# Expert lows, bias parts and variance plus epsilon on GpSimd, index arithmetic in pieces

## The diff under test

The low parts of the expert weights, the bf16 parts of the biases, and the variance plus epsilon with the negated mean of the layer norms move from VectorE to GpSimd. On GpSimd the lows of batch b-1 come after the normalised rows of batch b+1, and the bias parts after them in batches 1 and 2; the last batch's lows stand in the feed-forward stage. GpSimd's loop over batches is unrolled. The index arithmetic stays on VectorE, in three pieces, one each in batches 1, 2 and 3 between the low parts of the attention output and the key features. The constants rank_w are written at the start.

```diff
-        ve = sb("ve", [P, 2 * NB * T])
-        nm = sb("nm", [P, 2 * NB * T])
+        ve_cur = sb("ve_cur", [P, T])
+        part_st = sb("part_st", [P, 512])
         st2 = sb("st2", [P, T, 6])
-        mv2 = sb("mv2", [P, T, 2])
+        mv2 = sb("mv2", [P, NB * T, 2])
...
-                dve.tensor_scalar(ve[:, T * b:T * b + T], mv1[:, T * b:T * b + T, 1], LN_EPS, None, ALU.add)\
-                   .then_inc(ve_ready, 1)
-                dve.tensor_scalar(nm[:, T * b:T * b + T], mv1[:, T * b:T * b + T, 0], -1.0, None, ALU.mult)\
-                   .then_inc(ve_ready, 1)
-
-            def bf16_parts(whole, dst, m1, m2, count):
-
-
-                for n, m in enumerate((m1, m2)):
-                    dve.tensor_copy(dst, whole).then_inc(parts, 1)
-                    dve.wait_ge(parts, count + 2 * n + 1)
-                    dve.scalar_tensor_tensor(whole, dst, m, whole, ALU.mult, ALU.add).then_inc(parts, 1)
-                    dve.wait_ge(parts, count + 2 * n + 2)
-                dve.tensor_copy(dst, whole).then_inc(parts, 1)
...
+            for e in range(E):
+                dve.memset(rank_w[:, :, e], float(E - e)).then_inc(rank_ready, 1)
...
-            def shared_biases():
-                dve.tensor_copy(ident_bf[:], ident_sb[:]).then_inc(bf_consts, 1)
-                dve.tensor_copy(ones3[:], pm_sb[:, 0:1].to_broadcast([P, P])).then_inc(bf_consts, 1)
-                dve.wait_ge(in_moe, 64)
-                bf16_parts(row2(R_SB, 2 * H + D), bias3[:], pm_sb[:, 1:2], pm_sb[:, 2:3], 0)
-
-            def expert_biases():
-                bf16_parts(eb_st[:], eb3p[:], pm_sb[0:3 * E, 3:4], pm_sb[0:3 * E, 4:5], 5)
...
             def x1_stats(b):
                 dve.wait_ge(x1_ready, 2 * b + 2)
                 dve.sem_inc(held, 1)
-                stats(lambda t: x1[:, b * T + t, :], st2, mv2, T, st2_ready, mv2_ready, b + 1, True)
-                rows = bass.ds(b * T + NB * T, T)
-                dve.tensor_scalar(ve[:, rows], mv2[:, :, 1], LN_EPS, None, ALU.add).then_inc(ve_ready, 1)
-                dve.tensor_scalar(nm[:, rows], mv2[:, :, 0], -1.0, None, ALU.mult).then_inc(ve_ready, 1)
-                dve.wait_ge(ve_ready, 2 * b + 2 * NB + 2)
+                stats(lambda t: x1[:, b * T + t, :], st2, mv2[:, T * b:T * b + T, :], T, st2_ready, mv2_ready, b + 1, True)
+
+            def index_part(n):
+
+                size = (NB, S)[n]
+                dve.wait_ge(in_idx, 16)
+                v, neg = idf[:, n, :], idf[:, 2 + n, :]
+                link(idx_step, dve.tensor_copy(v, idx_i[:, n, :]))
+                link(idx_step, dve.tensor_scalar(neg, v, 0.0, float(size), ALU.is_lt, ALU.mult))
+                link(idx_step, dve.tensor_tensor(v, v, neg, ALU.add))
+                link(idx_step, dve.tensor_scalar(neg, v, 0.0, None, ALU.is_ge))
+                link(idx_step, dve.scalar_tensor_tensor(idf[:, 4 + n, :], v, float(size - 1), neg, ALU.is_le, ALU.mult))
+                link(idx_step, dve.tensor_scalar(v, v, 0.0, float(size - 1), ALU.max, ALU.min))
 
             def index_rows():
 
-
-                dve.wait_ge(in_idx, 16)
-                for n, size in ((0, NB), (1, S)):
-                    v, neg = idf[:, n, :], idf[:, 2 + n, :]
-                    link(idx_step, dve.tensor_copy(v, idx_i[:, n, :]))
-                    link(idx_step, dve.tensor_scalar(neg, v, 0.0, float(size), ALU.is_lt, ALU.mult))
-                    link(idx_step, dve.tensor_tensor(v, v, neg, ALU.add))
-                    link(idx_step, dve.tensor_scalar(neg, v, 0.0, None, ALU.is_ge))
-                    link(idx_step, dve.scalar_tensor_tensor(idf[:, 4 + n, :], v, float(size - 1), neg, ALU.is_le, ALU.mult))
-                    link(idx_step, dve.tensor_scalar(v, v, 0.0, float(size - 1), ALU.max, ALU.min))
...
-
-                for e in range(E):
-                    dve.memset(rank_w[:, :, e], float(E - e)).then_inc(rank_ready, 1)
...
@@ -1061,6 +1036,12 @@
                 else:
                     normalise(b - 1, 1)
                     output_lo(b - 1)
+                if b == 1:
+                    index_part(0)
+                elif b == 2:
+                    index_part(1)
+                elif b == 3:
+                    index_rows()
                 key_relu(b, 1, (2, 3))
...
-                for n in range(ECB):
-                    dve.wait_ge(ew_hi, b * ECB + n + 1)
-                    low(ew2[1][:, b * ECB + n, :], ew_st[:, n, :], ew2[0][:, b * ECB + n, :], ew_lo)
                 if b == 0:
                     x_stats(3)
-                elif b == 1:
-                    index_rows()
-                elif b == 2:
-                    shared_biases()
-                else:
-                    expert_biases()
...
             def norm_prepare(n):
 
-                pool.wait_ge(ve_ready, 2 * n + 2)
-                pool.sem_inc(pool_held, 1)
-                rows = bass.ds(n * T, T)
-                pool.tensor_tensor(rs_cur[:], ve[:, rows], neg_half[:, 0:T], ALU.pow).then_inc(cur_ready, 1)
-                pool.tensor_tensor(nm_cur[:], nm[:, rows], ones_sb[:, 0:T], ALU.mult).then_inc(cur_ready, 1)
+                if n < NB:
+                    pool.wait_ge(mv1_ready, n + 1)
+                    mv = mv1[:, n * T:n * T + T, :]
+                else:
+                    pool.wait_ge(mv2_ready, n - NB + 1)
+                    mv = mv2[:, (n - NB) * T:(n - NB) * T + T, :]
+                pool.tensor_scalar(ve_cur[:], mv[:, :, 1], LN_EPS, 1.0, ALU.add, ALU.mult).then_inc(ve_ready, 1)
+                pool.wait_ge(ve_ready, n + 1)
+                pool.tensor_tensor(rs_cur[:], ve_cur[:], neg_half[:, 0:T], ALU.pow).then_inc(cur_ready, 1)
+                pool.tensor_scalar(nm_cur[:], mv[:, :, 0], -1.0, 0.0, ALU.mult, ALU.add).then_inc(cur_ready, 1)
...
+            def expert_lo(b):
+
+                pool.wait_ge(ew_hi, ECB * b + ECB)
+                for n in range(ECB):
+                    pool.tensor_tensor(ew2[1][:, b * ECB + n, :], ew_st[:, n, :], ew2[0][:, b * ECB + n, :].bitcast(F32),
+                                       ALU.subtract).then_inc(ew_lo, 1)
+
+            def bias_parts(whole, dst, st, m1, m2, count):
+
+
+                for n, m in enumerate((m1, m2)):
+                    pool.tensor_copy(dst, whole).then_inc(parts, 1)
+                    pool.wait_ge(parts, count + 2 * n + 1)
+                    pool.tensor_scalar(st, dst, m, 0.0, ALU.mult, ALU.add).then_inc(part_step, 1)
+                    pool.wait_ge(part_step, 2 * (count // 5) + n + 1)
+                    pool.tensor_tensor(whole, whole, st, ALU.add).then_inc(parts, 1)
+                    pool.wait_ge(parts, count + 2 * n + 2)
+                pool.tensor_copy(dst, whole).then_inc(parts, 1)
 
             def attention(b, first):
                 if first:
@@ -1333,10 +1329,18 @@
                 if not first:
                     norm_prepare(b + 1)
                     norm_rows(b + 1, x_cur)
-
-            attention(0, True)
-            with pool.Fori(1, NB) as b:
-                attention(b, False)
+                    expert_lo(b - 1)
+                if b == 1:
+                    pool.wait_ge(in_id, 16)
+                    pool.tensor_copy(ident_bf[:], ident_sb[:]).then_inc(bf_consts, 1)
+                    pool.tensor_copy(ones3[:], pm_sb[:, 0:1].to_broadcast([P, P])).then_inc(bf_consts, 1)
+                    pool.wait_ge(in_moe, 64)
+                    bias_parts(row2(R_SB, 2 * H + D), bias3[:], part_st[:], pm_sb[:, 1:2], pm_sb[:, 2:3], 0)
+                elif b == 2:
+                    bias_parts(eb_st[:], eb3p[:], part_st[0:3 * E, :], pm_sb[0:3 * E, 3:4], pm_sb[0:3 * E, 4:5], 5)
...
+            for b in range(NB):
+                attention(b, b == 0)
...
             rows_low(NB)
-            for n in (NB + 1, NB + 2):
-                norm_prepare(n)
-                norm_x1(n)
+            norm_prepare(NB + 1)
+            norm_x1(NB + 1)
+            expert_lo(NB - 1)
+            norm_prepare(NB + 2)
+            norm_x1(NB + 2)
             rows_low(NB + 1)
             rows_low(NB + 2)
```

More of the change, by code:

```diff
@@ L217, in flamingo_block @@
         st1_ready, mv1_ready, ve_ready = (sem(n) for n in ("st1_ready", "mv1_ready", "ve_ready"))
+        part_step = sem("part_step")
         x_cur_in, cur_ready, held, pool_held, act_held = (
```

## The computation

```python
q = (layernorm(x) @ Wq + bq); k = ctx @ Wk + bk; v = ctx @ Wv + bv
qf, kf = relu(q @ Wf + bf), relu(k @ Wf + bf)
kv, k_sum = einsum("bshf,bshd->bhfd", kf, v), kf.sum(axis=1)
x = x + tanh(g_xattn) * (((qf @ kv) / (qf @ k_sum + 1e-8)) @ Wo + bo)
y = layernorm(x)
shared = ln(silu(y @ sw1.T + sb1) * (y @ sw2.T + sb2)) @ sw3.T + sb3
xm = y[index_b, index_t]
scores = sigmoid(xm @ eg_w.T + eg_b); top = argmax(scores + exp_bias)
expert = ln(silu(xm @ ew1.T + eb1) * (xm @ ew2.T + eb2)) @ ew3.T + eb3   # of the chosen expert
x = x + tanh(g_ffn) * shared.at[index_b, index_t].set(w0 * shared[index] + w1 * expert)
```

## The kernel as it stood

| what | value |
|---|---|
| median of three runs | 237.47 us |
| the profiled execution's own time | 233.98 us |
| its span | 232.2 us |
| TensorE busy | 181.2 us (78%) |
| VectorE busy | 183.7 us (79%) |
| ScalarE busy | 115.7 us (50%) |
| GpSimd busy | 114.5 us (49%) |
| VectorE's share of the chain that ended last | 51% |
| reciprocals in that chain | 11% |
| expert lows in that chain | 6% |

### Profiler output for the unedited kernel

One profiled execution on the slowest core, in us unless ns is written; L12 is line 12 of the kernel. 1 busy time (PEld: TensorE's weight loads), 2 busy tenths in 40 slices (PEclk: granted clock), 3 DMA queues, 4 the chain that ended last, 5 costly groups with the idle time before them and its releaser, 6 DMA issues.

```text
span 232.2 us, 4714 instructions
## 1 busy us (share of the span) xinstructions
PE 181.2 (78%) x1732; PEld 138.5 (60%) x1732; DVE 183.7 (79%) x411; ACT 115.7 (50%) x223; POOL 114.5 (49%) x124
## 2 busy tenths in 40 slices
PE   0797999769996899976999259956569999985910
PEld 0685766668564786656884249945457577763700
DVE  2785789988789977999469997796985567997991
ACT  3357974574833767437375450452353644544300
POOL 1167698005950049800930553466312367877871
PEclk9999999999999799996799958999997999999795
DMA  6998203500065000520020001025241511000001
GB/s 182 301 355 310 101 1 109 212 0 6 0 193 214 0 0 0 128 99 0 1 90 0 0 0 67 27 93 179 100 174 70 200 46 49 0 1 23 0 23 45
DMA packets 14223, 19.74 MB, mean 85 GB/s; under 512 B 1256, under 2 KB 11624, under 8 KB 14208
## 3 DMA queue, kind: packets, MB, share of 16 engines
q1 hardware_dynamic: 13312, 17.86, 23.1%
q0 software_dynamic: 608, 1.58, 2.2%
q10 hardware_dynamic: 288, 0.11, 0.2%
HBM read 11.16 MB, written 6.82 MB: 77 GB/s over the span
## 4 chain that ended last, share of the span: by engine, by line
DVE 51%; PE 28%; issue 8%; ACT 5%; POOL 3%; DMA 3%; SPq 0%; DVEq 0%; ACTq 0%; POOLq 0%
DVE at L1027 11%; DVE ews_lo L892 6%; PE bank L355 6%; PE bank L356 5%; PE bank L357 4%; PE bank L410 4%; PE bank L418 3%; PE bank L422 3%; DVE ctx_sb L1236 2%; DMA ctx_sb<-in_ctx_t 2%; DVE vv L1051 2%; DVE at L1030 2%; DVE st L898 2%; DVE ctx_lo L892 2%; DVE ctx_sb L1225 2%
## 5 line engine op out<-in xcount | busy, mean ns | idle before, releaser
L1027 DVE RECIPROCAL at<-at 128x512 f32<-128x512 f32 x8 | 26.7, 3343 | 0.0
L1309 POOL TENSOR_TENSOR xnT_lo<-full,xnT_hi 128x512 fp32r<-128x512 f32 x10 | 12.7, 1288 | 14.6 <-ACT full L676 14.6
L725 ACT ACTIVATE qf<-bank,cols_sb 128x512 f32<-128x512 f32 x24 | 14.8, 692 | 9.8 <-PE bank L410 9.8
L703 ACT ACTIVATE ctx_hi<-at 128x512 fp32r<-128x512 f32 x8 | 5.0, 630 | 27.6 <-DVE at L1030 27.6
L1322 POOL TENSOR_SCALAR ctx_hi<-ctx_sb 128x1024 fp32r<-128x1024 f32 x3 | 3.2, 1054 | 31.5 <-PE bank L410 31.5
L1290 POOL TENSOR_TENSOR rs_cur<-ve,neg_half 128x4 f32<-128x4 f32 x8 | 9.7, 1214 | 14.0 <-issue 8.9
L355 PE MATMUL bank<-wo_hi,ctx_hi 128*128 128x256 f32 x32 | 10.9, 341 | 5.6 <-DVE ctx_lo L892 5.6
L369 PE MATMUL bank<-ident_sb,xn 128*128 128x128 f32 x64 | 10.7, 317 | 5.4 <-ACT full L676 4.5
L892 DVE TENSOR_TENSOR ews_lo<-ew_st,ews_hi 128x512 fp32r<-128x512 f32 x12 | 14.8, 1283 | 0.1
L434 PE MATMUL bank<-qf,kvd 128*32 128x512 f32 x128 | 14.6, 595 | 0.3 <-issue 0.3
L719 ACT ACTIVATE kf<-bank 128x512 f32<-128x512 f32 x24 | 12.6, 595 | 3.4 <-PE bank L402 3.4
(11 more groups left out here) (237 smaller groups left out, 647.5 us busy)
## 6 DMA issues: line engine op xcount, KB each, us to landing
ew_st<-in_ew SPq DMA_DIRECT2D x4, 768.0 KB, 4.6
scratch_x<-xs SPq DMA_DIRECT2D x4, 512.0 KB, 4.2
scratch_sh<-kf SPq DMA_DIRECT2D x4, 512.0 KB, 2.9
out<-kf SPq DMA_DIRECT2D x4, 512.0 KB, 2.9
xs<-in_x SPq DMA_DIRECT2D x1, 1536.0 KB, 10.7
ctx_sb<-in_ctx_t SPq DMA_DIRECT2D x3, 512.0 KB, 4.7
x_cur<-xs SPq DMA_DIRECT2D x3, 512.0 KB, 3.9
ctx_sb<-in_ctx_t SPq DMA_DIRECT2D x2, 256.0 KB, 4.8
```

Of the source, the lines that this page charges most:

```text
L725: act.activation(qf[:, j, :], bank[2 + g][:], ACT.Relu, bias=col(C_BF)).then_inc(qf_act, 1)
L1027: dve.reciprocal(at[:, c, :], at[:, c, :]).then_inc(rden_ready, 1)
L1309: pool.tensor_tensor(pair[1][:, m, :], full[:, m, :], pair[0][:, m, :].bitcast(F32), ALU.subtract)\
```

## A guess before measuring

VectorE was taken as the engine waited for at every attention handover. Lateness of 15.7 us, less deductions for TensorE, index pieces and slower subtractions, left about 11.5 us of gain: 226 us predicted, range 221 to 232.

## Measured

The kernel now needs 4.7% less time.

The changed kernel takes 224.72 us (median of four runs, 224.36 to 225.19) against 236.48 us (median of four, 234.5 to 238.86; one run more than in the table of the kernel before): 11.8 us less, ratio 0.953 with a 95% interval of 0.945 to 0.961. The ratios leave out disturbed executions, longer than the kernel's others at a lower granted clock: two of four with the index arithmetic back in one piece, one of five with two useless reciprocals per batch, and the timelines of these two kernels are of such executions.

A forecast was written before the change was run, and what follows sets the result against it.

The forecast's parts named there:

- late at the handover between batches: Attention stage: VectorE starts the reciprocal after its input is ready, 4.83 us late at the second handover.
- summed the lateness to 15.7 us: Four handovers: 3.4 us at the first, 4.8 at the second, about the same at the third, 2.75 at the last.
- about 1 us at each of three handovers for TensorE: Deduction from the gain: TensorE has little idle time left once its wait of 2.54 us is gone.
- 1 us for slower subtractions: Deduction from the gain: VectorE's subtractions slow down when they meet GpSimd's, about 1 us.
- the index pieces: Index arithmetic returning on VectorE, near 1.2 us in each of three batches, mostly inside short waits for TensorE.
- 3.4 forecast: Gain at the first handover: reciprocal at 39.28 with its input at 35.87 in the timelines, 3.4 us.
- the next limit: TensorE in the attention batches: little idle time left once its wait of 2.54 us is gone.
- the lows at 3.8 us: GpSimd's cost for three expert lows, 3.8 us, fitting in its gap of 17.13 us, which shrinks with the batch.
- the bias parts at 5 to 6 us: GpSimd's cost for the bias parts, about 5 to 6 us, fitting with the lows in its gap of 17.13 us.
- The later fetches: Next expert rows and context fetched up to 7 us later, landing about when they are wanted.
- the strongest way to a slower kernel: GpSimd's stretched chain outgrows a batch, delaying split context and loads some 2 to 3 us a batch: about 244 us.

## Afterwards

### Why the prediction was right

The forecast was 226 us (221 to 232); the kernel took 224.72 us.

**The main cause, right.** The forecast said that VectorE is late at the handover between batches, with expert lows and index or bias work behind the kvd copies while ScalarE's denominators lie ready, and that the change gives back this lateness. Measured: the reciprocals that had no wait before them now wait 1.82, 3.60, 3.60 and 0.73 us for ScalarE. The main cause of the 11.8 us is this: the first reciprocal of each handover no longer starts late. From the kvd copies to it the two timelines differ by 14.9 us over the four handovers. With one useless reciprocal of 3.35 us put into the wait of 3.60 us in two batches the kernel took 225.3 us, 0.6 us above the 224.7 us without and within the spread of the runs; with two in each it took 230.4 us. So it is the lateness that counts, and not VectorE's 20.5 us less of busy time. These two kernels try it at the second and third handover; for the first and fourth it is read from the timelines.

**The size of the gain, near, and in part by luck.** The forecast summed the lateness to 15.7 us (14.9 measured) and took off about 1 us at each of three handovers for TensorE, which has little idle time, 1 us for slower subtractions and 0.2 us for the index pieces, which left 11.5 us. In the traces the first handover gives 3.30 us (3.4 forecast), and the batches shrink by 3.28, 2.09 and 3.76 us, 12.4 us in all. TensorE is busy for 25.37 of 26.49 us and 24.28 of 24.90 us in two of them: it is the next limit, as forecast. Over the three batches its time without work fell from 9.3 to 3.6 us. It also kept its clock. The granted clock was 0.94 and 0.88 of full speed over the second and third of these windows before and 1.00 after; in the kernel before, 32 small matmuls behind the wait of 2.54 us took 1.92 us that take 1.06 us at 2.4 GHz. In the next batch the first 18 matmuls of the output projection took 3.95 us and take 2.23 us. The forecast had not counted that as a gain. On the other side it had nothing for the longer stage behind the attention and nearly nothing for the index pieces; that these errors nearly cancel is luck.

**The index pieces, mis-sized.** The forecast gave each of the three 1.2 us, mostly inside waits for TensorE (0.2 us of cost in its sum). Next to GpSimd's new work they took 2.9 us in batches 1 and 2 (from 47.89 to 50.79 us in the first) and 1.1 us in batch 3, and in batches 1 and 2 TensorE then waited 1.01 us for the key features behind them. With the bias parts put back on VectorE, GpSimd was idle beside the first piece; it took 1.2 us, and that batch was 1.1 us shorter (25.36 instead of 26.49 us). So 1.2 us is the piece alone, and the other 1.7 us are waits for GpSimd's bias parts beside it. Three of its six operations hold them: they took 0.59, 1.14 and 0.45 us instead of 0.16 each, and ended at 48.48, 49.86 and 50.54 us, where GpSimd's instructions ended at 48.45, 49.84 and 50.53.

**The slowdown between VectorE and GpSimd, right in kind and wrong in form.** The forecast had it as subtractions that get slower, 1 us. The traces show a wait for the whole instruction: with only the lows moved, a cast of 128x4 took 2.38 us, from 0.03 us after the start of GpSimd's 2.38 us addition to 0.03 us after its end. Moved alone, the lows brought 6.2 of 11.8 us (229.5 us against 235.7), because the index arithmetic left behind them inherited that wait and made the reciprocal of the second handover 3.9 us late. The Trainium skill (SBUF — State Buffer, Who interferes with whom) says that VectorE and GpSimd share a port pair under an exclusive lock, held for the whole instruction by whichever issued first, and that copies and casts can need it, in a mode that uses both port pairs. By that rule the trace agrees: 2.38 us against 0.16 us. The same section of the Trainium skill also says that a VectorE instruction with one SBUF input outside the two-port modes does not contend; the reciprocal beginning at 42.28 us beside GpSimd's lows (41.52 to 45.30 us) took 3.34 us, as everywhere.

**The parts, not additive.** With the lows moved alone the kernel took 229.5 us, 6.2 us less than before; with everything but the lows moved it took 226.2 us, 9.5 us less. That is 15.7 us in two parts, against 11.8 us for the whole. The parts share one wait of 3.6 us: the lows alone made the reciprocal 0.47 us late at the second handover, against 4.83 us when the index arithmetic stood behind them. With the bias parts put back alone the kernel took 225.6 us. They made the reciprocal 2.1 us late at two handovers, and in return the index pieces of batches 1 and 2 took 1.2 us instead of 2.9.

**GpSimd's side: it fits, with the bias parts too small in the forecast.** The forecast put the lows at 3.8 us and the bias parts at 5 to 6 us. They took 3.8 to 4.2 and 7.5 to 7.6 us, and in batch 1 they ended 0.28 us before the context split began. It was a near thing: the strongest way to a slower kernel that the forecast named, GpSimd's own chain growing longer than a batch, would have begun there. The later fetches cost nothing, as forecast: that of the next expert rows was issued at 45.48 us instead of 37.54 in batch 1, these fetches took 4.9 us at the median, and ScalarE began on the rows at 54.51 without a wait.

**Missed: the stage behind the attention.** From the fourth handover on, the profiled run after took 2.7 us longer than that before, of which the forecast had nothing. 1.5 us lie in the first 21 us. There the last subtractions of the attention output took 2.35 us beside GpSimd (1.37 us plus a wait of 0.15 us in the kernel before), and the output projection began at a granted clock of 0.50 (1.2 GHz) for 4.6 us instead of 3.0 us. Another 0.9 us lie in the next 44 us at a granted clock of 0.89 instead of 0.96. This is read from one trace of each kernel and was not tried separately. The same rest of the kernel took 106.7 us in the trace with the lows alone moved and 106.6 us with all but the lows moved, between the 105.1 us before and the 107.8 us after, so its cause stays open. The medians are 3.0 us further apart than the profiled runs, so part of it may be the spread between executions.

### What to carry to other kernels

Ask what an engine has in its queue between producing an operand and needing the answer; here work was free up to the wait of 3.60 us, and of 6.5 us above it 5.1 us came through, so parts that share one such wait must be judged together, not one by one. Before moving work between VectorE and GpSimd, look at which operation will be next to the other engine's long instructions: a cast of four columns cost as much here as that whole instruction (2.38 us), and moving the first operation away passed the wait on to the next.

### What the runs showed that I had not expected

- The wait behind a GpSimd instruction did not depend on the size of VectorE's operation: casts of 128x4 and 128x128, 0.16 and 0.22 us in the kernel before, took 2.38 and 2.44 us beside additions of 2.38 and 2.41 us.
- Three lows of 128x512 take 1.90 us alone and 4.1 us beside GpSimd, so more than half of the time I counted as the lows' own was a wait for GpSimd.
- TensorE's clock did not follow the size of its wait alone. With the lows alone moved it fell to 0.54 of full speed from 78 to 81 us behind a wait of 1.84 us; with two useless reciprocals a wait of 2.00 us in the same place was followed by 1.00.
